# A top-p graph network: where the count pass, the flag branch, the logits and the loop of VectorE stand

### What does this kernel compute?

```python
def adj_from_feats(Xa, W1, W2, W3):
    logits = (Xa @ W1) @ W2 @ (Xa @ W3).T
    order = argsort(-logits, axis=1)
    vals = take_along_axis(logits, order, axis=1)
    csum = cumsum(softmax(vals, axis=1), axis=1)
    k_i = sum(csum < 0.9, axis=1) + 1            # top-p: the fewest largest entries that reach 0.9
    keep = arange(N)[None, :] < k_i[:, None]
    ...                                          # back in the order of columns, -inf where not kept
    return softmax(masked, axis=1)

h = relu(layernorm(x))                           # X below
S = adj + eye(N)
R = S / clip(S.sum(axis=1, keepdims=True), 1e-12)
Z, Xf, Xa = 0, h, h
for s in range(2):
    A = adj_from_feats(Xa, W1, W2, W3)
    Xf = R @ Xf
    Xa = A @ Xa
    Z = Z + (Xf @ U1s[s] + Xa @ U2s[s])
out = x + layernorm(h + Z) * gamma + beta
```

### Which lines change?

Five things are changed. VectorE's step 1 loop body holds four tiles instead of two, with the tiles that are left over written out behind it. The count pass writes its comparison without an accumulator; the running sum follows at once, and its last column is the count. The flags are reduced per quarter of the partitions, and four register loads are added up in place of four copies, a second reduction and one load; in step 1 the mask is made ahead of the branch, and again inside it where a row needed more work. In step 1 TensorE turns two groups before it makes the first chunk of logits in between, and each chunk stands between the subtraction of one group and the turn of the next. On ScalarE the exponential of step 0 stands two groups earlier, and the halvings of step 1 keep minus half the threshold, which saves one small operation in each.

```diff
@@ -211,6 +211,19 @@
                 body(j * 2 + 1, j, 1)
             body(T - 2, PAIRS - 1, 0)
             body(T - 1, PAIRS - 1, 1)
+
+        def tiles_by_four(engine, body):
+
+            body(0, 0, 0)
+            body(1, 0, 1)
+            with engine.Fori(0, (PAIRS - 2) // 2) as g:
+                body(g * 4 + 2, g * 2 + 1, 0)
+                body(g * 4 + 3, g * 2 + 1, 1)
+                body(g * 4 + 4, g * 2 + 2, 0)
+                body(g * 4 + 5, g * 2 + 2, 1)
+            for j in range(1 + (PAIRS - 2) // 2 * 2, PAIRS):
+                body(j * 2, j, 0)
+                body(j * 2 + 1, j, 1)
 
         def is_tile(i, k):
 
@@ -669,8 +682,8 @@
                         rows_of_Xa(i, par)
                     if m == 13:
                         rows_of_B(i)
-                    if m in (11, 12) and has(i, 2):
-                        exp(0, i + 2, par, m - 11)
+                    if m in (9, 10) and has(i, 2):
+                        exp(0, i + 2, par, m - 9)
                 if not has(i, 1):
                     rows_of_Xa(i, par)
                     take_xT(T + i)
@@ -697,28 +710,26 @@
 
             def level(i, par, k):
 
-                step_up = ratio(k + 1)
+                u, step_up = minus_half[par], ratio(k + 1)
                 mean, spread = (step_up + 1 / step_up) / 2, (step_up - 1 / step_up) / 2
                 if k == 0:
                     act.wait_ge(exp_made, 2 * (T + i + 1))
                     nc.scalar.activation(act_goal, S_part[par][0], ACT.Identity, bias=S_part[par][1])
-                nc.scalar.activation(half_t, minus_t[par], ACT.Copy, scale=-0.5)
+                    act.drain()
+                    nc.scalar.activation(act_goal, act_goal, ACT.Copy, scale=P_TOP)
+                    act.drain()
+                nc.scalar.activation(short, u, ACT.Identity, bias=act_goal, scale=float(N))
+                nc.scalar.activation(unread[:, 0:N], E[par][:, 0:N], ACT.Relu, bias=u, scale=0.5, accum_out=above_t[par])
                 act.drain()
-                if k == 0:
-                    nc.scalar.activation(act_goal, act_goal, ACT.Copy, scale=-P_TOP)
-                    act.drain()
-                nc.scalar.activation(short, half_t, ACT.Identity, bias=act_goal, scale=float(N))
-                nc.scalar.activation(unread[:, 0:N], E[par][:, 0:N], ACT.Relu, bias=minus_t[par], accum_out=above_t[par])
+                nc.scalar.activation(unread[:, 0:N], E[par][:, 0:N], ACT.Sign, bias=u, scale=0.5, accum_out=signs[par])
                 act.drain()
-                nc.scalar.activation(unread[:, 0:N], E[par][:, 0:N], ACT.Sign, bias=minus_t[par], accum_out=signs[par])
+                nc.scalar.activation(short, signs[par], ACT.Identity, bias=short, scale=u)
                 act.drain()
-                nc.scalar.activation(short, signs[par], ACT.Identity, bias=short, scale=half_t)
-                act.drain()
-                nc.scalar.activation(factor, short, ACT.Sign, bias=above_t[par])
+                nc.scalar.activation(factor, short, ACT.Sign, bias=above_t[par], scale=-0.5)
                 act.drain()
                 nc.scalar.activation(factor, factor, ACT.Copy, bias=mean, scale=spread)
                 act.drain()
-                nc.scalar.activation(minus_t[par], minus_t[par], ACT.Copy, scale=factor)
+                nc.scalar.activation(u, u, ACT.Copy, scale=factor)
                 act.drain().then_inc(t_moved, 1)
 
             def step1(i, j, par):
@@ -869,7 +880,7 @@
                 nc.vector.tensor_reduce(col["neg_max"], mx8, AX.X, ALU.max)
                 dve.drain()
                 if s == 1:
-                    nc.vector.memset(minus_t[par], -BOTTOM * ratio(0))
+                    nc.vector.memset(minus_half[par], -BOTTOM * ratio(0) / 2)
                 nc.vector.tensor_scalar(nb[par], col["neg_max"], -1.0 / FS ** 2, math.log(RSC), ALU.mult, ALU.add).then_inc(max_made, 1)
 
             def take_logits(s, i, par):
@@ -968,9 +979,11 @@
 
 
                 c, n = col, count[:, 0:N]
-                nc.vector.tensor_scalar(n, E[par][:, 0:N], c["v_star"], 0.0, ALU.is_equal, ALU.add, accum_out=c["tmp"])
-                dve.drain()
-                nc.vector.scalar_tensor_tensor(out=c["reach"], in0=c["tmp"], scalar=c["v_star"], in1=c["mass_gt"],
+                nc.vector.tensor_scalar(n, E[par][:, 0:N], c["v_star"], None, ALU.is_equal)
+                dve.drain()
+                nc.vector.tensor_tensor_scan(n, n, n, 0.0, ALU.add, ALU.max)
+                dve.drain()
+                nc.vector.scalar_tensor_tensor(out=c["reach"], in0=count[:, N - 1:N], scalar=c["v_star"], in1=c["mass_gt"],
                                                op0=ALU.mult, op1=ALU.add)
                 nc.vector.tensor_scalar(c["tmp2"], c["mass_gt"], 1 - SLACK, c["goal"], ALU.mult, ALU.is_ge)
                 dve.drain()
@@ -980,24 +993,17 @@
                 dve.drain()
                 gather_flags()
 
-                nc.vector.tensor_tensor_scan(n, n, n, 0.0, ALU.add, ALU.max)
-
             def gather_flags():
 
-                c = col
                 nc.vector.transpose(flagsT[:, :], flags[:, :])
                 dve.drain()
-                nc.vector.tensor_reduce(c["bad"], flagsT[:, :], AX.X, ALU.max)
-                dve.drain()
-                for q in range(4):
-                    nc.vector.tensor_copy(w_win[0:1, q:q + 1], c["bad"][32 * q:32 * q + 1, :])
-                dve.drain()
-                nc.vector.tensor_reduce(flag_i[0:1, :], w_win[0:1, 0:4], AX.X, ALU.max)
+                nc.vector.tensor_reduce(flag_i[:, :], flagsT[:, :], AX.X, ALU.max)
                 dve.drain()
 
             def any_flag():
 
-                return dve.value_load(flag_i[0:1, 0:1], min_val=0, max_val=1)
+                a, b, c, d = [dve.value_load(flag_i[32 * q:32 * q + 1, 0:1], min_val=0, max_val=1) for q in range(4)]
+                return a + b + c + d
 
             def peel(par):
 
@@ -1032,9 +1038,9 @@
             def keep_by_count(s, par):
 
 
-                c = col
-                e, flagged = E[par][:, 0:N], choice[:, 0:N]
                 count_equals(par)
+                if s == 1:
+                    mask_by_count(s, par)
                 with dve.If(any_flag() != 0):
                     peel(par)
                     with dve.If(any_flag() != 0):
@@ -1042,9 +1048,17 @@
                     with dve.Else():
                         dve.drain()
                     dve.drain()
+                    if s == 1:
+                        mask_by_count(s, par)
                 with dve.Else():
                     dve.drain()
-                dve.drain()
+                if s == 0:
+                    mask_by_count(s, par)
+
+            def mask_by_count(s, par):
+
+                c = col
+                e, flagged = E[par][:, 0:N], choice[:, 0:N]
                 nc.vector.tensor_tensor(c["tmp"], c["goal"], c["mass_gt"], ALU.subtract)
                 nc.vector.reciprocal(c["tmp2"], c["v_star"])
                 nc.vector.tensor_scalar(c["below"], c["v_star"], 1.0 - 2.0 ** -24, None, ALU.mult)
@@ -1070,7 +1084,7 @@
                     nc.vector.memset(c["t"], BOTTOM * ratio(0))
                 else:
                     dve.wait_ge(t_moved, i * LEVELS)
-                    nc.vector.tensor_scalar(c["t"], minus_t[par], -1.0, None, ALU.mult)
+                    nc.vector.tensor_scalar(c["t"], minus_half[par], -2.0, None, ALU.mult)
                 dve.drain()
                 nc.vector.tensor_scalar(c["goal"], S[par], P_TOP, None, ALU.mult)
                 dve.drain()
@@ -1196,7 +1210,7 @@
                 if has(i, 1):
                     search(1, i + 1, 1 - par, between, LEVELS)
 
-            tiles(dve, step1)
+            tiles_by_four(dve, step1)
             sum_Z(T - 1, PAIRS - 1, 1, lambda c: None)
 
         @block.tensor
@@ -1407,18 +1421,27 @@
                 if has(i, 2):
                     logits(1, i + 2, j + 1, par, (0, 1))
                 pe.wait_ge(mask_made, T + i + 1)
-                for q in range(NG + 1):
-                    if q < NG:
-                        if q == 0 and not is_tile(i, 0):
-                            pe.wait_ge(lo_left1, i * NG)
-                        if q >= 2:
-                            pe.wait_ge(lo_left1, i * NG + q - 1)
-                        turn_blocks(q % 2, q, EM, turned1)
-                    if q >= 1:
-                        pe.wait_ge(hi_made1, i * NG + q)
-                        subtract_hi((q - 1) % 2, wide_ring[q - 1], q - 1, hi_taken1)
-                    if has(i, 2) and q + 2 < NCH:
-                        logits(1, i + 2, j + 1, par, (q + 2,))
+
+                def turn1(q):
+                    if q == 0 and not is_tile(i, 0):
+                        pe.wait_ge(lo_left1, i * NG)
+                    if q >= 2:
+                        pe.wait_ge(lo_left1, i * NG + q - 1)
+                    turn_blocks(q % 2, q, EM, turned1)
+
+                def take_hi1(q):
```

(16 more changed lines are left out.)

### What did one profiled run look like?

The page is one execution under the profiler, slowest core; times in us unless marked ns, Lnnn a source line. Parts: engine busy times, 40 slices in busy tenths (PEclk is TensorE's granted clock), DMA queues, the critical chain, the costliest instruction groups (busy, mean ns, idle before and its releaser), DMA issues.

```text
span 3806.6 us, 46664 instructions
## 1 busy us (share of the span) xinstructions
PE 2950.0 (77%) x13340; PEld 1459.9 (38%) x13340; DVE 2777.8 (73%) x5283; ACT 2078.0 (55%) x3266; POOL 795.8 (21%) x761
## 2 busy tenths in 40 slices
PE   6984898989898989898846545768676867686866
PEld 3442444444444444444422222333333333333332
DVE  3325767677777777777642888888888888888894
ACT  2332444444444444443322685878787878787870
POOL 1220100000010000000000022424242434243442
PEclk8996999999999999999977877889898989898977
DMA  4222222222221212121115100010101010101010
GB/s 164 71 68 88 66 72 86 81 76 89 68 95 65 94 66 91 66 91 67 66 46 194 62 28 28 28 55 27 55 28 55 27 55 28 55 27 55 28 53 17
DMA packets 117265, 245.80 MB, mean 65 GB/s; under 512 B 26932, under 2 KB 43828, under 8 KB 110385
## 3 DMA queue, kind: packets, MB, share of 16 engines
q1 hardware_dynamic: 117040, 243.76, 19.1%
HBM read 150.85 MB, written 92.86 MB: 64 GB/s over the span
## 4 chain that ended last, share of the span: by engine, by line
PE 38%; DVE 37%; issue 7%; DVEq 7%; ACT 3%; DMA 2%; another core or an unknown queue 2%; SPq 1%; POOLq 1%; POOL 0%; ACTq 0%
DVE masked L883 11%; DVE masked L910 6%; PE pL L1263 5%; PE pT L1276 5%; DVE cols L916 4%; PE pR L1291 4%; PE pR L1292 4%; PE pR L1293 4%; PE pZ L1217 3%; DVEq L1046 3%; DVE masked L971 3%; PE pT L1217 3%; DVE masked L1057 2%; DVE U L1059 2%; PE pX L1217 2%
## 5 line engine op out<-in xcount | busy, mean ns | idle before, releaser
L883 DVE SCALAR_TENSOR_TENSOR masked<-E,cols 128x3327 bf16<-128x3327 f32 x213 | 802.1, 3766 | 11.2
L633 ACT ACTIVATE ring<-pT 128x512 f16<-128x512 f32 (+1 forms) x364 | 206.1, 566 | 900.7 <-PE pT L1276 840.7
L1276 PE MATMUL pT<-ident,U 128*128 128x128 f32 x676 | 141.4, 342 | 461.4 <-DVE cols L1100 399.9
L1263 PE MATMUL pL<-K,qs 128*128 128x512 bf16 (+1 forms) x1092 | 337.0, 453 | 194.4 <-DVE E L863 149.2
L863 DVE TENSOR_SCALAR_CACHE_REDUCE E<-pL 128x512 f32<-128x512 f32 (+1 forms) x364 | 231.3, 652 | 229.2 <-PE pL L1263 198.6
L713 ACT ACTIVATE unread<-E,more_cols 128x3327 uint8<-128x3327 f32 x125 | 383.9, 3071 | 8.6
L711 ACT ACTIVATE unread<-E,more_cols 128x3327 uint8<-128x3327 f32 x125 | 381.9, 3055 | 0.0
L1291 PE MATMUL pA<-XA,ring 128*128 128x512 f16 x884 | 337.2, 381 | 0.0
L1292 PE MATMUL pA<-XA,ring 128*128 128x512 f16 x884 | 336.9, 381 | 0.0
L1293 PE MATMUL pA<-XA,ring 128*128 128x512 f16 x884 | 336.7, 381 | 0.0
L1276 PEld LDWEIGHTS pT<-ident,U 128*128 128x128 f32 x676 | 96.2, 173 | 542.9 <-issue 345.4
(11 more groups left out here) (270 smaller groups left out, 6375.5 us busy)
## 6 DMA issues: line engine op xcount, KB each, us to landing
AD<-rt_dram SPq DMA_DIRECT2D x26, 1664.0 KB, 7.2
AD<-in_adj_dram SPq DMA_DIRECT2D x25, 1663.5 KB
rt_dram<-ring SPq DMA_DIRECT2D x156, 256.0 KB, 2.0
zt<-h_plus_z SPq DMA_DIRECT2D x39, 256.0 KB, 2.7
h_plus_z<-XN SPq DMA_DIRECT2D x26, 256.0 KB, 2.2
q_dram<-E SPq DMA_DIRECT2D x26, 256.0 KB, 2.2
unread<-q_dram SPq DMA_DIRECT2D x26, 256.0 KB, 2.7
t_next<-XN SPq DMA_DIRECT2D x26, 256.0 KB, 2.1
```

What stands on the lines that cost most here:

```text
L883: nc.vector.scalar_tensor_tensor(out=choice[:, 0:N], in0=E[par][:, 0:N], scalar=c["t"], in1=E[par][:, 0:N], op0=ALU.is_gt, op1=ALU.mult, a ...
L1263: last = nc.tensor.matmul(pL[(par + c) % 2][:, 0:w], qs[par][:, a, :], K[:, c * CHUNK:c * CHUNK + w], start=(a == 0), stop=(a == 2))
L1276: last = nc.tensor.matmul(pT[bank][:, b % GB, :], src[:, b * P:(b + 1) * P], ident[:, :], is_transpose=True, start=(b % GB == 0), stop=Fal ...
```

### How long did it take before?

| | us |
|---|---|
| median of 3 runs (lowest, highest) | 3807.37 (3805.22, 3812.27) |
| the profiled execution, its own time | 3808.45 |
| its span in the profile | 3806.6 |
| TensorE busy | 2950.0 (77%) |
| VectorE busy | 2777.8 (73%) |
| ScalarE busy | 2078.0 (55%) |
| GpSimd busy | 795.8 (21%) |

### What happened to the run time?

Change in run time: +3.8%.

The changed kernel takes 3951.46 us (median of 4 runs, 3949.47 to 3953.93) against 3807.03 us before: ratio 1.0377, interval 1.0359 to 1.0395. It is 144 us slower. Its profiled span is 3951.5 us, with TensorE busy for 2969.0 and VectorE for 2680.6 us: VectorE does less work and takes longer, so the loss is in waiting.

What follows compares the result with a forecast made beforehand. It took VectorE's serial passes to bound step 1, and the wait for TensorE's last R product to absorb step 0's changes. Terms +32 - 13 + 30 - 2 gave about +45: 3850 us, range 3780 to 3900.

Steps and rivals of the forecast that it cites:

- the new order of the logits: Step 1, TensorE: each chunk waits behind a subtraction; +2 us on 14 to 20 tiles without a jump back, +30 us.
- the uncovered flag branch with the shorter count pass: Step 1, VectorE: count pass, copies, loads and branch together, +0.6 to 1.8 us per tile, +16 to 47; summed as +32.
- the jumps back: VectorE's step 1 loop: the longer body drops six of ten jumps back, 2.21 us each, -13 us.
- Step 1 is VectorE's, one pass behind another: Step 1: VectorE's passes over a tile run one after another, so gains or losses there lie on the path.
- The count pass at twice the rate: Step 1, VectorE: without its accumulator the count pass falls from 3.68 to about 1.9 us, -1.8 per tile.
- The copies gone: Step 1, VectorE: the four copies and the second reduction go, -0.9 us per tile.
- The uncovered load and branch: Step 1, behind the mask's drain: +2.4 to 3.6 us uncovered, +0.3 for each of three more loads, +3.3 to 4.5.
- Step 0: 0: Step 0: VectorE waits for TensorE's last R product, so earlier exponential and shorter flag only lengthen that wait; 0 us.

### Why was the prediction wrong?

The direction was right, the size was not: 45 us of loss were forecast and 144 came, outside the range. Two terms of the sum were too small, the new order of the logits (30 us forecast, 89 measured) and the uncovered flag branch with the shorter count pass (32 forecast, 67 measured); the jumps back were sized about right. The main cause of the outcome is that two waits were put on VectorE's path in step 1, and they are independent: with TensorE's old order put back alone the kernel took 3862 us instead of 3951 (89 us less), with the old count pass, flag and branch put back alone 3884 us (67 us less), and with both 3794 us (157 us less, 15 us faster than the kernel before).

*Step 1 is VectorE's, one pass behind another.* Right. Over twenty tiles in the middle of step 1 the mean tile went from 63.2 to 68.0 us (by the mask's reciprocals in the traces): from count pass to reciprocal 23.0 to 25.5 us, from there to the last chunk of logits 11.8 to 14.7 us; the passes between got 0.6 us shorter.

*The order of the logits: +2 us on the 14 to 20 tiles without a jump back, nothing on the others, +30 us.* This term failed worst; undoing it is worth 89 us, 85 of them in step 1 by the traces of the kernel with and without the new order. Of these 85, 57 come from 19 tiles without a jump back, which lose 3.0 us each and not 2 (13.7 us from mask to last chunk in place of 10.5). Before, a chunk was multiplied while ScalarE copied the halves, and a round took 1.83 us, ended by ScalarE. Now subtraction, chunk and turn follow one another between two of ScalarE's copies, and the chunk is in the chain: at the same clock a round takes 2.16 us. Another 20 us come from the four tiles behind a jump back, which I took as unharmed and which are the worst: 19.2 us in place of 13.0. There the granted clock stays at 0.50, 1.2 GHz, through the whole stretch, where a chunk takes 1.49 us instead of 0.81 and a turn 1.06 instead of 0.60 to 0.66; a round then takes 3.4 us. The last 8 us come from one tile without a jump back that stayed at 0.50 too. Nothing in the term allowed for the lower clock.

What keeps the clock down was not tested, and it is not the jump alone. Ahead of its mask TensorE had stood idle for 17.9 us in the tile behind the jump back and for 16.6 to 19.7 us in tiles in which the clock rose some 5 us later. In the tile near the end that stayed at 0.50 TensorE begins as in those, with two turns, two subtractions and a chunk at the same distances from the mask. Over all five runs with the new order the clock stayed at 0.50 in 24 of 26 tiles behind a jump back and in 8 of 94 others; with the old order (the kernel before, and the two runs in which that order was put back) it rose in all 72 tiles, also behind a jump back (0.62 to 0.71 in the mean). So it came only with the new order, and mostly behind a jump back.

*The count pass at twice the rate: -1.8 us.* Right: 3.68 to 1.96 us. The Trainium skill, "VectorE: DVE Perf Modes", in its section on the perf-mode tier table, gives tensor_scalar on fp32 in SBUF the 2× mode; the trace agrees, with 128x3327 from float32 to uint16 in 1.96 us and no accumulator.

*The copies gone: -0.9 us.* Right in itself, but the loads that replace them cost more.

*The uncovered load and branch: +2.4 to 3.6 us, and 0.3 us for each of three more loads, +16 to 47 us net.* The mechanism was right and its place too: the branch comes behind the mask's last drain, and VectorE stands still there for 134 us in 25 of the 26 tiles, 5.4 us each. The step that failed is the price of a load. In the one tile that goes into the branch instead of jumping over it, four loads leave 3.26 us and one leaves 0.79: 0.82 us for each further load, not 0.3, which is 1.6 us a tile or 41 us in all. With one load and the jump the wait was 1.35 to 3.8 us, 2.5 us in the mean, and I had put 2.4 to 3.6 on it. The net change per tile was 2.5 us instead of 0.6 to 1.8, and the whole group 67 us, some 9 of them in step 0. Place and number both matter: with the mask still ahead but one load and the copies the kernel took 3925 us, and with four loads behind the old running sum 3897 us, near the 3884 us with one load there. The running sum had been covering the branch for nothing, 7.09 us in every tile; it was moved ahead of the flag, and the mask that took its place ends in a drain.

*Step 0: 0, because VectorE waits there for TensorE's last R product.* Nearly right in size, but by another wait. Its branch waits 6.3 us instead of 3.6 in each tile, and at its end the kernel is 9 us late (3 and 6 us in two other runs with the same step 0). The wait for the R product hardly moved (36.7 to 45.1 us in all). The earlier exponential took away a wait for ScalarE of 5 us per tile, and as much came back as a wait for the rows of Xa that ScalarE copies a little later: 91.5 us in the kernel with order, count pass, flag and branch put back. The longer branch is taken out of that wait, which falls to 47.4 us in the changed kernel.

*Six jumps back less: -13 us.* Right where the old order stands: with order, count pass, flag and branch put back, the rest (the loop over four and ScalarE's two changes) is 15 us faster than before. None of that is the earlier exponential's: step 0 of that kernel ends at 1998.4 us in the trace, before at 1998.5. Of the rest 11 us are idle time of the jumps; ScalarE's shorter halvings were not tried alone. In the changed kernel itself the longer loop body is worth 48 us (3999.61 us with the loop over two), because a jump back now mostly brings a tile at the lower clock too (in eight of ten). The loop over four hides damage that the new order does; it is not a cause of the loss.

How the parts join: 89 + 67 - 15 = 141 of the 144 us. The jump costs 0.6 us in some tiles and 2.8 to 3.0 in others (1.35 and 3.6 to 3.8 us with one load, less the 0.79 of the load), and the start times of the instruction packets in the trace tell them apart: a packet of 8 KB starts in each of the 13 long waits of that run and in none of the 12 short ones. The Trainium skill, "Runtime: NRT & Kernel Launch", section on instruction fetch mechanics, says that a taken branch to code outside the fetched window has to wait for its fetch. The traces agree: in the changed kernel VectorE goes on 1.7 to 2.1 us after the packet's start in the 18 tiles that have one.

### What carries over to other kernels?

In this kernel a branch on a value of the chip cost its loads and its jump in full where the queue ahead of it was drained, so issue a long operation that doesn't depend on it right before the branch, as the kernel before did with its running sum; and read one register, not four. When matmuls are moved between the steps of a chain that two engines run in turn, ask whether they still fill the other engine's time or have become part of the chain, and price them at the lower clock too where TensorE has just stood idle. A change that looks like a gain inside a changed kernel (here the loop over four, 48 us) may be paid mostly by damage beside it: with the damage undone it is worth 15 at most.

### What was not expected of the hardware?

- A register load of one value on VectorE's queue takes about 0.82 us, and four of them follow one another: 3.26 us without a jump, 3.8 to 6.4 us with it.
- TensorE can be busy for 15.2 of 19.2 us and be granted no more than 0.50 of its clock all that time, mostly in the tile behind a jump back; with a slightly different order of the same work it is at 0.68 in the mean of 13.6 us, with matmuls at both levels in the trace.
- The jump back itself was 2.2 to 2.4 us of idle time in the kernel before (loop over two, old order) and 3.1 to 3.3 us in the changed kernel (loop over four). The length of the loop body does not decide it: the changed kernel with the loop over two had 3.2 to 3.5 us. One instruction packet starts in each jump of the kernel before and two in each jump of the changed kernel with either loop.
